# A GNN kernel with 26 instead of 22 tiles of stored edge blocks, own rows taken from SBUF, and a wider source histogram

## The diff under test

Three things are done at once. 26 tiles instead of 22 are counted into stored blocks. A pass from 1 to 4 then gathers 23 tiles instead of 27: 138 groups instead of 162, and `DSTEPS` is 126. In pass 0 the sorting and building of the stored tiles starts every 8 steps instead of every 10, with each of its stages drawn together; the tiles left for sorting in passes 1 and 3 are 13 and 10 instead of 15 and 12. The numbers of weighted tiles stay (8 in pass 0, 13 in pass 5), though they are other tiles. Stored tiles end at steps 1 and 3 of the six of a gathered tile, where they ended at step 2 of it.

In passes 1 to 3 a tile's own rows, for the (1 + eps) term and the residual, are read from the plane rows that SBUF holds anyway, where a 128 KB transfer from DRAM brought them to a buffer of their own. Pass 4 keeps that transfer.

The source histogram in pass 2 is made in 49 groups of 18 columns, one every second step from step 4 on, each by two wide comparisons, where it was made in 147 groups of 6, one a step, by two comparisons a column.

```diff
-DENSE = [t for t in range(NT - 2) if t * 22 // (NT - 2) != (t + 1) * 22 // (NT - 2)]
+STORED = 26
+DENSE = [t for t in range(NT - 2) if t * STORED // (NT - 2) != (t + 1) * STORED // (NT - 2)]
 ND = len(DENSE)
 DENSE_PASSES = (1, 2, 3, 4)
-WEIGHTED = {0: DENSE[1:16:2], 5: sorted(DENSE[1::2] + DENSE[6:16:8])}
+WEIGHTED = {0: DENSE[1:16:2], 5: DENSE[1::2]}
...
 DSTEPS = GT * (len(SPARSE[1]) - 2)
-BINNED = [(0, t) for t in DENSE] + [(1 if j < 15 else 3, t) for j, t in enumerate(SPARSE[1])]
-BIN_AT = [10 * i for i in range(ND)] + [3 + 11 * (i % 15) for i in range(NT - ND)]
+APART = 8
+SORTED1 = 13
+BINNED = [(0, t) for t in DENSE] + [(1 if j < SORTED1 else 3, t) for j, t in enumerate(SPARSE[1])]
+BIN_AT = [APART * i for i in range(ND)] + [3 + 10 * (i % SORTED1) for i in range(NT - ND)]
 BUILT = [(0, t) for t in DENSE] + [(5, t) for t in WEIGHTED[5]]
 PACE = GT * (NT - len(WEIGHTED[5])) // len(WEIGHTED[5]) - 1
-BUILD_AT = [10 * i for i in range(ND)] + [PACE * i for i in range(len(WEIGHTED[5]))]
+BUILD_AT = [APART * i for i in range(ND)] + [PACE * i for i in range(len(WEIGHTED[5]))]
 SUMMED = [(k, t) for k in (0, 5) for t in WEIGHTED[k]]
 NB = 13
-OXN = 8
+OXN = 12
 OWN = 3
 QN = 7
 QA = 4
...
-STOREB = 24
+STOREB = 20
 MCR = 120
 PACK_AT = [1 + 25 * i // 8 for i in range(len(SPARSE[5]))]
-LASTB = {0: 28, 5: 7 + PACE}
+LASTB = {0: 26, 5: 7 + PACE}
...
-    [dict(O=-1, Z=1, T=2, H=3, L=4, X=4, F=5, Q=6, F2=7, Q2=8, F3=9, N=10, R=11, S=12)] + \
+    [dict(O=-1, Z=1, T=2, H=3, L=4, X=4, F=5, Q=6, F2=7, Q2=8, F3=9, N=9, R=10, S=11)] + \
     [dict(O=-1, Z=1, T=2, L=3, F=4, GT=5, G=6, LG=7), dict(Z=1, T=2, L=3, F=4, Q=5, F2=6, N=7)]
...
+        if k in DENSE_PASSES:
+            taken = {e for e, *_ in ends}
+            last = next(e for e in itertools.count(last) if e % GT in (1, 3) and e not in taken)
+        else:
+            last += (2 - last) % GT
+        ends.append((last, q, "dense" if k in DENSE_PASSES else "weighted", i))
     assert len({e for e, *_ in ends}) == NT
     return sorted(ends)
 
...
+HCH = 18
+NHG = NCH // HCH
+assert NHG * HCH == NCH
+ONES_AT = {4 + 2 * h: h for h in range(NHG)}
+COUNT_AT = {g + 1: h for g, h in ONES_AT.items()}
+assert max(COUNT_AT) < GROUPS[2]
 WIDEN = {}
...
         SRCI, OHI = ecols(0, i32), ecols(2, i32)
         SHI, SLO = ecols(1), ecols(0)
-        assert HB + 3 * EW + 2 * (HALF * (P + NT + 1) // 2) <= AB_AT
-        OHW = HALF * (P + NT + 1) // 2
-        OHL = [HH[:, HB + 3 * EW + n * OHW:HB + 3 * EW + n * OHW + HALF * P // 2].bitcast(bf16).rearrange("p (c m) -> p c m", c=HALF)
-               for n in range(2)]
-        OHH = [HH[:, HB + 3 * EW + n * OHW + HALF * P // 2:HB + 3 * EW + (n + 1) * OHW].bitcast(bf16)[:, 0:HALF * NT].rearrange("p (c m) -> p c m", c=HALF)
-               for n in range(2)]
+        assert HB + 3 * EW <= AB_AT
 
         spot, limit = [0], [PL]
 
...
         OHC = OHCU[:, WT * P // 2:WT * P // 2 + WT * BC // 2].bitcast(bf16).rearrange("p (k c) -> p k c", k=WT)
+        OHL = OHCU[:, 0:HCH * P // 2].bitcast(bf16).rearrange("p (c m) -> p c m", c=HCH)
+        OHH = OHCU[:, HCH * P // 2:HCH * P // 2 + HCH * NT // 2].bitcast(bf16).rearrange("p (c m) -> p c m", c=HCH)
+        SLOP, SHIP = bank(7, HCH, 288), bank(7, HCH, 320)
         BCNT = scratch(NT)
         BSUM = scratch(NT)
...
         def one_hot_places(u, n):
-            return places(n - 11, 10) if BUILT[u][0] == 0 else places(n - 4, PACE)
+            return places(n - 9, APART) if BUILT[u][0] == 0 else places(n - 4, PACE)
 
         def weighted_places(u, n):
 
-            return places(n - 13) if BUILT[u][0] == 0 else places(n - 5, PACE)
+            return places(n - 11) if BUILT[u][0] == 0 else places(n - 5, PACE)
 
         def weighted_bank(u, pos):
...
-                h = own(k, p)
-                if h >= 2:
-                    sp.wait_ge(s_u, nth(*divmod(NT + h - 2, NT)) + 1)
-                rows = feats_dram if k == 4 else planes[k]
-                sp.dma_start(HS[:, h % 2 * D:(h % 2 + 1) * D], rows[q * P:(q + 1) * P, 0:D]).then_inc(s_hs[h % 2], 16)
+                if p >= 2:
+                    sp.wait_ge(s_t, nth(4, p - 2) + 1)
+                sp.dma_start(HS[:, p % 2 * D:(p % 2 + 1) * D], feats_dram[q * P:(q + 1) * P, :]).then_inc(s_hs[p % 2], 16)
 
             def widened_of(q):
...
                 if k == 3:
-                    sp.wait_ge(s_hist, NH)
...
                     for name, p in events(k, g):
-                        if name == "O":
+                        if name == "O" and k == 4:
                             load_own(k, p)
...
             def block_ranks(b, n):
-                if n == 2:
+                if n == 1:
                     pe.wait_ge(s_bd, 3 * b + 1)
                     mm(bank(7, NT), tri[:, :], BCNT, start=True, stop=True).then_inc(s_bp, 1)
-                if n == 9:
+                if n == 6:
                     pe.wait_ge(s_bd, 3 * b + 2)
                     for c in range(WT):
                         last = mm(bank(7, 5 * BC, 64), OHR[:, c, :], MVF[:, c, :, :],
...
                 pe.wait_ge(s_oh, g + 1)
-                for j in range(HALF):
-                    last = mm(bank(7, NT), OHL[g % 2][:, j, :], OHH[g % 2][:, j, :], start=g == 0 and j == 0,
-                              stop=g == NH - 1 and j == HALF - 1, skip_group_check=True)
+                for j in range(HCH):
+                    last = mm(bank(7, NT), OHL[:, j, :], OHH[:, j, :], start=g == 0 and j == 0,
+                              stop=g == NHG - 1 and j == HCH - 1, skip_group_check=True)
                 last.then_inc(s_hist, 1)
 
...
-                    h = own(k, p)
-                    pe.wait_ge(s_hs[h % 2], 16 * (h // 2 + 1))
-                    held.append(HS[:, h % 2 * D:(h % 2 + 1) * D])
+                    pe.wait_ge(s_hs[p % 2], 16 * (p // 2 + 1))
+                    held.append(HS[:, p % 2 * D:(p % 2 + 1) * D])
                 for o, v in enumerate(held):
                     for b in range(2):
                         last = nc.tensor.transpose(bank(2, P, o * D + b * P), v[:, b * P:(b + 1) * P], ident[:, :])
...
-                    if k == 2 and 5 <= g < 5 + NH:
-                        histogram(g - 5)
+                    if k == 2 and g in COUNT_AT:
+                        histogram(COUNT_AT[g])
...
             def one_hot(g):
-                if g >= 2:
-                    dve.wait_ge(s_hist, g - 1)
-                for k in range(HALF):
-                    c = slice(g * HALF + k, g * HALF + k + 1)
-                    v.tensor_scalar(OHL[g % 2][:, k, :], LANES1, SLO[:, c], None, ALU.is_equal)
-                    last = v.tensor_scalar(OHH[g % 2][:, k, :], LANES1[:, 0:NT], SHI[:, c], None, ALU.is_equal)
-                last.then_inc(s_oh, 1)
+                if g:
+                    dve.wait_ge(s_hist, g)
+                c = slice(g * HCH, (g + 1) * HCH)
+                v.tensor_copy(SLOP, SLO[:, c])
+                V.link(v.tensor_copy(SHIP, SHI[:, c]))
+                v.tensor_tensor(OHL, LANES1.unsqueeze(1).broadcast_to((P, HCH, P)), SLOP.unsqueeze(2).broadcast_to((P, HCH, P)), ALU.is_equal)
+                v.tensor_tensor(OHH, LANES1[:, 0:NT].unsqueeze(1).broadcast_to((P, HCH, NT)),
+                                SHIP.unsqueeze(2).broadcast_to((P, HCH, NT)), ALU.is_equal).then_inc(s_oh, 1)
 
             def background(k, g):
...
-                if k == 2 and 4 <= g < 4 + NH:
-                    one_hot(g - 4)
+                if k == 2 and g in ONES_AT:
+                    one_hot(ONES_AT[g])
...
                 if k == 3:
                     if g == 0:
-                        dve.wait_ge(s_hist, NH)
+                        dve.wait_ge(s_hist, NHG)
...
                 if k in (1, 2, 3):
-                    h = own(k, p)
-                    hs = HS[:, h % 2 * D:(h % 2 + 1) * D]
-                    dve.wait_ge(s_hs[h % 2], 16 * (h // 2 + 1))
+                    r = rebuilt(k, q // 3)
+                    hs = plane(0, q).bitcast(f32)
+                    dve.wait_ge(s_rl[r % 3], 16 * (r // 3 + 1))
...
                 else:
-                    last = v.tensor_tensor(u, bank(layer_bank(k), D), HS[:, own(k, p) % 2 * D:(own(k, p) % 2 + 1) * D] if k in (1, 2, 3) else tile(X, q), ALU.add)
+                    last = v.tensor_tensor(u, bank(layer_bank(k), D), plane(0, q).bitcast(f32) if k in (1, 2, 3) else tile(X, q), ALU.add)
```

More of the change, by code:

```diff
@@ L1 @@
+import itertools
 import concourse.bass as bass
@@ L1441, in _sequence @@
             last = BUILD_AT[BUILT.index((k, q))] + LASTB[k]
-        ends.append((last + (2 - last) % GT, q, "dense" if k in DENSE_PASSES else "weighted", i))
+        if k in DENSE_PASSES:
[4 more added lines that the diff above has]
+        ends.append((last, q, "dense" if k in DENSE_PASSES else "weighted", i))
     assert len({e for e, *_ in ends}) == NT
@@ L1942, in planes_stored @@
             return 16 * len(range(j, m, 2))
-        def own(k, p):
-            return (k - 1) * NT + p
```

(20 more changed lines are left out.)

## What the kernel has to compute

```python
edge_index = jnp.stack([src, dst])
x = _layernorm(x + _L0_gnn_ref(x, src, dst, edge_weight, ...))   # pass 0
    # msgs = edge_w[:, None] * x[edge_src]; x_neigh = segment_sum(msgs, edge_dst)
    # out = x @ w_self.T + x_neigh @ w_neigh.T; rows divided by their norm
x = _layernorm(x + _L1_gnn_ref(x, edge_index, W1, b1, W2, b2, eps, gamma, beta))   # passes 1, 2, 3
    # for l in range(3): agg = segment_sum(h[src], dst); z = (1 + eps) * h + agg
    #     m = relu(z @ W1 + b1) @ W2 + b2; h = relu(layer_norm(m + h) * gamma + beta)
x = _layernorm(x + _L2_gnn_ref(x, W_gc, b_gc, ..., src, dst))    # pass 4, then 64 experts
    # deg_out = segment_sum(ones, src); deg_in = segment_sum(ones, dst)
    # m = segment_sum((feats * rsqrt(deg_out))[src], dst) * rsqrt(deg_in)
    # x = m @ W_gc + b_gc + feats @ W_res + b_res; x + mixture of experts (top 2); batch norm
x = _layernorm(x + _L3_gnn_ref(x, src, dst, edge_weight, weight, diag, bias))      # pass 5
    # e1 = segment_sum(edge_w[:, None] * x[src], dst); (x - e1 * (diag + 1)) @ weight + bias
```

## The kernel as it stood

| | |
|---|---|
| median of three executions | 5322.2 us (5318.11 to 5330.34) |
| profiled execution: its time, its span | 5321.41 us, 5319.7 us |
| busy share: TensorE, VectorE, ScalarE, GpSimd | 86%, 73%, 42%, 66% |
| chain that ended last | TensorE 25%, GpSimd 21%, VectorE 13%, DMA 12%, issue 11% |
| mean DMA rate over the span | 219 GB/s |
| granted TensorE clock, mean | 0.938 of full |

### Profiler output for the unedited kernel

How to read it: one execution, slowest core, us unless ns; L and a number is a source line. 1 busy time by engine, 2 the same in 40 slices (tenths; PEclk the granted TensorE clock), 3 DMA queues, 4 the chain that set the end, 5 groups by cost and what they waited for, 6 DMA issues and landing times.

```text
span 5319.7 us, 94713 instructions
## 1 busy us (share of the span) xinstructions
PE 4573.8 (86%) x30541; PEld 4024.3 (76%) x30541; DVE 3898.5 (73%) x13997; ACT 2239.5 (42%) x5711; POOL 3529.2 (66%) x3561
## 2 busy tenths in 40 slices
PE   5999997698887998878888699985989967999997
PEld 3878774488886888868888688884888834888885
DVE  6888889288897999959998455557877746555553
ACT  3888886233332333324444233331323313444442
POOL 6776767677776777767777577772334363777776
PEclk8999999799998999989999799997999967999998
DMA  6444444788889888898888988884999953443343
GB/s 162 132 130 124 131 130 136 235 265 268 263 272 308 265 267 269 267 311 288 285 286 278 322 264 263 262 253 150 318 314 313 310 142 96 113 114 113 112 113 99
DMA packets 623132, 1162.87 MB, mean 219 GB/s; under 512 B 111690, under 2 KB 362696, under 8 KB 622348
## 3 DMA queue, kind: packets, MB, share of 16 engines
q0 software_dynamic: 232544, 720.10, 44.7%
q1 hardware_dynamic: 390090, 436.63, 24.9%
HBM read 1044.61 MB, written 113.05 MB: 218 GB/s over the span
## 4 chain that ended last, share of the span: by engine, by line
PE 25%; POOL 21%; DVE 13%; DMA 12%; issue 11%; SPq 0%; ACT 0%; DVEq 0%; POOLq 0%; ACTq 0%
POOL slot_rows L2367 15%; DMA slot_rows<-planes,REC 6%; PE PS L2696 4%; PE PS L2705 4%; POOL ring L2367 4%; PE PS L2528 3%; PE PS L2443 3%; PE PS L2466 3%; DMA plane_rows<-planes 2%; DVE slot_picks L3045 2%; PE PS L2440 2%; PE PS L2488 2%; PE PS L2591 1%; POOL more L2367 1%; DVE HH L3231 1%
## 5 line engine op out<-in xcount | busy, mean ns | idle before, releaser
L2367 POOL DMA_INDIRECT slot_rows<-planes,REC x1944 | 1879.4, 967 | 717.9 <-issue 608.2
L2466 PE MATMUL PS<-plane_rows,wide_blocks 128*128 128x256 f32 (+1 forms) x8624 | 1228.4, 295 | 17.4 <-DVE plane_rows L3426 11.9
L2466 PEld LDWEIGHTS PS<-plane_rows,wide_blocks 128*128 128x128 f32 x8624 | 1118.3, 196 | 27.6 <-DVE plane_rows L3426 12.1
L2910 ACT ACTIVATE wide_blocks<-HH 128x512 fp32r<-128x512 uint8 x1232 | 685.6, 574 | 762.5 <-PE PS L2466 709.5
L2440 PE MATMUL PS<-slot_rows,slot_picks 128*128 128x256 f32 (+1 forms) x3888 | 716.5, 305 | 279.3 <-DMA slot_rows<-planes,REC 271.5
L2440 PEld LDWEIGHTS PS<-slot_rows,slot_picks 128*128 128x128 f32 x3888 | 562.1, 197 | 375.2 <-DMA slot_rows<-planes,REC 324.8
L2367 POOL DMA_INDIRECT ring<-in_x,REC x555 | 536.3, 966 | 218.9 <-issue 154.1
L2443 PE MATMUL PS<-ring,pick 128*128 128x256 f32 x2082 | 577.6, 408 | 116.4 <-DMA ring<-in_x,REC 63.1
L2367 POOL DMA_INDIRECT ring<-table,REC x486 | 465.2, 957 | 225.8 <-issue 215.4
L2443 PEld LDWEIGHTS PS<-ring,pick 128*128 128x128 f32 x2082 | 394.8, 201 | 235.4 <-DMA ring<-in_x,REC 80.5
L3045 DVE TENSOR_SCALAR slot_picks<-iotab,REC 128x128 fp32r<-128x128 bf16 x1944 | 448.5, 303 | 64.6 <-PE PS L2440 60.0
(11 more groups left out here) (367 smaller groups left out, 8259.2 us busy)
## 6 DMA issues: line engine op xcount, KB each, us to landing
HH<-in_L_gnn_w SPq DMA_DIRECT2D x240, 512.0 KB, 5.9
HH<-dense_blocks SPq DMA_DIRECT2D x616, 112.0 KB
planes<-HN SPq DMA_DIRECT2D x196, 256.0 KB, 4.5
plane_rows<-planes SPq DMA_DIRECT2D x64, 768.0 KB, 8.7
slot_rows<-planes,REC POOLq DMA_INDIRECT x1944
HS<-planes SPq DMA_DIRECT2D x147, 128.0 KB
dense_blocks<-HH SPq DMA_DIRECT2D x22, 784.0 KB, 3.8
more<-in_L_gnn_b SPq DMA_DIRECT2D x120, 128.0 KB, 7.3
```

The costliest lines, as they stand in the source:

```text
L2367: pool.indirect_dma_start(to, None, planes[k] if dense else tables[k], bass.IndirectOffsetOnAxis(ap=at_rows, axis=0)).then_inc(s_slot[slot ...
L2466: last = mm(bank(5 + n % 2, w), WIDE[:, at_block:at_block + P], plane(m, t, w), start=t == 0 and m == 0, stop=t == NT - 1 and m == 1, skip ...
L2910: fn(WIDE[:, e % XA * XW:e % XA * XW + w], AB[n % QA][:, lo:lo + w], ACT.Copy).then_inc(s_ax, 1)
```

## Measured

Run time went up by 0.63%.

The changed kernel takes 5359.18 us (median of 8, 5348.8 to 5364.87) against 5323.32 us for the kernel before (5318.11 to 5333.84): a ratio of 1.0063, 95% interval 1.0051 to 1.0074. It is 36 us slower. The profiled execution has a span of 5360.1 us.

The account below looks back on a forecast made before the run. The prediction took TensorE to replace GpSimd as the bound in passes 1 to 4. Gains of 120 + 20 + 18 = 158 us, less 28 us in pass 0, left 130 us less: 5190 us, between 5110 and 5280.

Parts of the forecast that it names:

- The price of pass 0, 28 us: Pass 0: building 26 tiles instead of 22, 8 steps apart, saturates TensorE and VectorE with a tenth more work, costing 28 us.
- TensorE as the one bound of pass 0: Pass 0, first 478 us: TensorE busy 422.8, VectorE 399.3; a tenth more was said to saturate both, not TensorE alone.
- Passes 1 to 4: 158 us less: TensorE replaces GpSimd as bound: 40 us less in passes 1, 3 and 4, 20 in pass 2, 18 from own rows.
- The sum behind these 158 us: Passes 1 to 4, stretch with stored blocks: 126 steps of 4.05 us on TensorE, 510 us, some 545 with stalls.
- Own rows, 6 us in each of three passes, and the histogram: Boundary loses an 8.6 us transfer, 6 us gained per pass; wider one-hots relieve VectorE, histogram products limit pass 2 to 20.
- The rival that was named: TensorE stalls as large a share as before: passes 1 to 4 give 10 us each, pass 0 costs 60; slower 0.07.

## Looking back

### Why the prediction was wrong

The forecast was 5190 us, 130 less than before, from 158 us gained in passes 1 to 4 and 28 lost in pass 0. Measured were 36 us more. The main cause is pass 0: it grew by 117 us, and 91 of these come from starting the stored tiles every 8 steps instead of every 10. With 22 tiles, 8 instead of 10 steps apart moved the first gather of pass 1 from 1056.2 to 1146.8 us and the kernel from 5366.7 to 5456.9 us, while going on to 26 tiles added 13.7 us to pass 0. Passes 1 to 4 gained 86 us instead of 158, mainly because two of them waited for a sorting that the change had drawn together. With pass 0 at its forecast price and all else as measured the kernel would have taken some 5270 us; with passes 1 to 4 as forecast and pass 0 as measured, some 5287.

- **The price of pass 0, 28 us (too small by a factor of four; the step that failed).** The prediction saw that TensorE and VectorE were nearly full there and added "a tenth". It should have counted work per step, a step being one group of three gathers, against the 3.75 us that GpSimd needs for them. Between 200 and 600 us before, TensorE had 3.92 us of work a step, ScalarE 3.59 and VectorE 3.61: one engine above GpSimd's pace, and a step took 4.15 us. With the starts 8 apart they had 4.46, 4.35 and 4.17 us, all three above it, and a step took 4.88. The first 150 steps of pass 0, within which the weighted tiles are made, took 719 us instead of 613: 106 of the 117 us. The gathers that remain are then issued in lighter steps, and these don't fall under GpSimd's pace: the last 69 steps of pass 0 took 3.81 us each with 22 tiles 8 apart and 3.86 with 22 tiles 10 apart. So packing work into fewer steps gives almost nothing back: 22 tiles packed closer end later than 22 tiles spread out. ScalarE, in which most of a tile's one-hots and copies are made, was not in the prediction at all.
- **What the pair of runs with 22 tiles leaves open.** Both have the sorting drawn together. In pass 0 TensorE waited 77.0 us for VectorE's sorting after the change and 2.6 us before; with 22 tiles 10 apart it waited 39.0 us for it, and pass 0 was only 12.6 us longer than before. Of the 77.0 us only 5.4 lie between 200 and 600 us, where 63 of the 106 us were lost, so there this wait is not the cause. Whether starts 8 apart would cost less with the sorting of pass 0 spread was not tried.
- **TensorE as the one bound of pass 0 (wrong).** It was the engine with the largest busy share after the change, 91% between 200 and 600 us. Taking three of four products of the weighted tiles away cut its busy time there from 366 to 312 us of 400, and the step from 4.88 to 4.80 us (0.18 us less over 100 steps); pass 0 gained 27 us. The Trainium skill, Perfetto Trace Analysis, section "Identifying the Most-Contended Engine", says to optimise the engine with the highest occupancy first, but to judge TensorE's headroom by the busy share of its weight loads (or its share of peak) and not of its matmuls. Weight loads were busy 309.6 of the 400 us, 77%, under ScalarE's 89% and VectorE's 86%, so by that section ScalarE came first. This trace agrees in so far as relieving TensorE gave little. With its products thinned, ScalarE was busy 91% and VectorE 89% of these 400 us, TensorE waited 41.0 us for ScalarE's copies instead of 10.8, and VectorE 22.4 us for ScalarE's weighted copies. How the 4.80 us divide between their work and their waits stays open, since no run took work from either of them alone. A formula for the step from the spacing alone (1.17 us plus 29.6 us over the steps between starts) failed too: with starts 8.67 apart it gave a pass 0 of 1110 us, and 1137.5 were measured.
- **Passes 1 to 4: 158 us less (the bound was right, a cost was overlooked).** The reasoning was that GpSimd's pace gives way to TensorE's. It held: with the sorting in passes 1 and 3 spread over its former 12 steps, passes 1 to 4 took 598.1, 617.9, 633.0 and 636.3 us, 153 us less than before in sum. As changed they gave back 86. Of the missing 67 us, 63 lie in passes 1 and 3 and come from the sorting drawn together into 10 steps: it left one step instead of two between VectorE's last stage (operations of 2.6 us) and TensorE's products from it, and TensorE waited 30.0 us for it in pass 1 and 24.0 in pass 3. The run that put this back also began the sortings every 11 steps instead of every 10, and does not part the two. Pass 3 gained less than pass 1 even so (27.7 us against 53.3 from before to this run); its normalising steps, which the change also moves one step forward, were not tried apart from the rest. The diff shows these stage numbers; the prediction passed over them, because the sum of VectorE's work fell. With that one piece put back the kernel takes 5298.8 us, 0.42% less than before (0.25 to 0.58%), with the costly pass 0 still in it.
- **The sum behind these 158 us (close in part by luck).** It took 126 steps of 4.05 us, 510 us of TensorE work, for the stretch of a pass that carries stored blocks, and 545 with stalls. But its own rows give more work than that: 508.5 us busy before plus 31 for the added products are 540, 4.28 us a step. What made up for it is that TensorE's busy time did not rise by 31 us: it was 557.4 us in pass 1 before, 557.9 after and 545.0 with the sorting spread, since the busy time for one product fell (see the last section). That 153 us came so near to 158 with forecasts of 46, 26, 46 and 40 us for the four passes and 53, 30, 28 and 43 measured is luck too.
- **Own rows, 6 us in each of three passes, and the histogram (not confirmed).** With 22 tiles 10 apart, pass 2 has both and gained 3.9 us together. In the chain, the end of a pass, from the start of the last loads of plane rows to the next pass's first gather, took 69.3 us before and 62.8 after in pass 1, 67.4 and 64.6 in pass 2, and 56.1 and 64.9 in pass 3. The transfer of own rows is gone from it, but in passes 1 and 2 another load of plane rows stands in its place (the last two took 9.17 and 7.39 us in pass 1). The wide comparisons took 86 us of work from VectorE in pass 2, where it was not the bound, and TensorE, which had waited 4.2 us for the one-hots, now waits 30.7 us for the comparisons (2.55 and 1.07 us long) that are made one step ahead of it. That there is one buffer for them instead of two is not the cause: no wait of VectorE for these products is in its list.
- **The experts (not foreseen).** The part behind pass 4 took 1647.2 us instead of 1637.6. Pass 5 has no share in it, though its 13 weighted tiles are others: from its first gather to the end of the span it took 838.6 us before, 838.2 after, and 837.2 to 839.1 in all runs. The 10 us lie before it, among the experts: from the first to the last of the products with their first weights it took 570 us before, 564 and 570 in the two runs with 22 tiles, and 577 to 586 in all with 26. Nothing in the diff touches the experts, and the cause stays open.
- **The rival that was named.** Slower, because TensorE's stalls keep their share in passes 1 to 4 so that these give back 40 us, and pass 0 costs 60, gave 5345 us. Measured were 86 and 117 us. So its direction was right and pass 0 cost more still; the stalls came back in two of the four passes only, at the sorting.

### What to carry to other kernels

In a program of fixed steps on several engines that wait for one another, compute each engine's work per step in every phase and compare it with the pace of the slowest feeder; when a change raises several of them past that pace at once, the step grows by more than the busiest engine's share, and relieving that engine alone gives little back. Work packed into fewer steps is not paid back by the light steps that remain if another engine sets a least time for every step, as the gathers did here with 3.75 us. And a stage's distance to its consumer is a quantity of its own: one step less between them, with starts every 10 steps instead of every 11, cost 30 us a pass here, about what four tiles fewer to gather gained.

### What the runs showed of the hardware

The granted clock was lower where TensorE had less to do: between 200 and 600 us it was 0.97 of the upper level (2.4 GHz) at 366 us of matmul busy time in 400, and 0.94 at 312 us. In pass 3 it was 0.91 with the sorting drawn together, where TensorE waited for it, and 0.93 with it spread. What these differences cost was not parted from the rest.

The busy time that the profile gives TensorE for a product of one and the same shape (128x128 by 128x256) differed with what fed it. Divided by the number of products, it was 184 ns before for those with gathered rows (3888 of them, 716.5 us busy) and 142 ns for those with stored blocks (8624, 1228.4 us). After the change, with fewer waits for gathers, it was 157 ns for the first (3312, 518.8 us) and 137 ns for the second (10192, 1393.6 us). So TensorE's busy time in each of the passes 1 to 4 stayed within 6 us of what it was, though each has over 200 more matmuls, and busy shares of two kernels don't compare as work. That the waits for gathers are what made the difference is argued from these two kernels and was not tried alone. These figures count overlapping products once; the mean length of a single one, which the profile lists beside them, was 305 and 295 ns before, 291 and 292 ns after.
